# Expert rows loaded in quadrants and turned by VectorE in 32x32 blocks

### What is the reference?

```python
x = x + xattn(layernorm(x), ctx, ctx, ...)            # 32 x 128 tokens of 128, 16 heads, 77 keys
n = layernorm(x)                                      # then the expert part:
top_v, top_i = top_k(cosine(n @ Wp.T, sim) / temp, 2) # 2 of 8 experts for each token
gate = softmax(top_v)
h  = gelu(n @ W1[e] + b1[e])                          # 128 -> 512, float32
eo = h @ W2[e] + b2[e]                                # 512 -> 128
out = x + sum over the two experts of gate * eo
```

### What does the change do?

The rows of a tile come in four transfers, one for each block of 32 dimensions. Transfer b fills partitions 32b to 32b+31 with four pieces of 32 numbers each: rows i, 32+i, 64+i and 96+i of the tile, dimensions 32b to 32b+31. VectorE's `transpose`, which turns each 32x32 block in place, then gives the tile with dimensions on the partitions, straight from SBUF to SBUF. The turn on TensorE and the copy from PSUM are gone, and with them the semaphore between them. The 129th numbers come with the last transfer and now lie on partitions 96 to 127, in four columns; so `didx` is made by four operations on 32 partitions and one number each, where one operation on 128 partitions made it. `skip` holds four times as many columns, of 0 or 1, and the factor has moved into the four operations.

```diff
-        xt = sb("xt", [P, FRING, ROW])
+        xt = sb("xt", [P, FRING, BLOCKS, BLOCK + 1])      # BLOCK = 32, BLOCKS = 4
...
@@ load_tile, SyncE
-                after_tile(sp, FE["xtT_done"], j - FRING)
+                after_tile(sp, FE["xtT_ready"], j - FRING)
...
-                sp.dma_start(xt[:, r, :], lists[bass.ds(row, P), :]).then_inc(xt_loaded[r], 16)
+                for b in range(BLOCKS):
+                    n = BLOCK + (b == BLOCKS - 1)
+                    sp.dma_start(xt[b * BLOCK:(b + 1) * BLOCK, r, :, 0:n],
+                                 lists[bass.ds(row, P), b * BLOCK:b * BLOCK + n].rearrange("(a i) d -> i a d", i=BLOCK)
+                                 ).then_inc(xt_loaded[r], 16)
@@ tile, TensorE
-                if has(j, 2, N_TILES):
-                    r, q = m % 2, (m + 2) % FRING
-                    after_dma(pe, xt_loaded, j + 2, q)
-                    after_tile(pe, FE["xtT_ready"], j)
-                    nc.tensor.transpose(turned_rows(j + 2, r), xt[:, q, 0:D], identf[:, :]).then_inc(FE["xtT_done"], 1)
@@ table_rows, VectorE
-                nc.vector.tensor_scalar(skip[:, a:z], tabs[part][2][:, 0:z - a], iota_p[:, 0:1], float(SKIP), ALU.is_gt, ALU.mult
-                                        ).then_inc(skip_ready, 1)
+                nc.vector.tensor_tensor(skip[:, :, a:z], tabs[part][2][:, 0:z - a].unsqueeze(1).to_broadcast([P, BLOCKS, z - a]),
+                                        iota_b[:, :].unsqueeze(2).to_broadcast([P, BLOCKS, z - a]), ALU.is_gt).then_inc(skip_ready, 1)
@@ places, VectorE
-                nc.vector.tensor_tensor(didx[:, r:r + 1], xt[:, r, D:D + 1], skip[:, j:j + 1] if known(j) else
-                                        skip[:, bass.ds(j, 1)], ALU.add).then_inc(FE["didx_ready"], 1)
+                last = slice(P - BLOCK, P)
+                for a in range(BLOCKS):
+                    done = nc.vector.scalar_tensor_tensor(didx[a * BLOCK:(a + 1) * BLOCK, r:r + 1],
+                                                          skip[last, a, j:j + 1] if known(j) else skip[last, a, bass.ds(j, 1)],
+                                                          float(SKIP), xt[last, r, a, BLOCK:BLOCK + 1], ALU.mult, ALU.add)
+                done.then_inc(FE["didx_ready"], 1)
@@ tile, VectorE
-                    after_tile(dve, FE["xtT_done"], j + 3)
-                    nc.vector.tensor_copy(xtT[:, r, :], turned_rows(j + 3, r)).then_inc(FE["xtT_ready"], 1)
+                    q = (m + 3) % FRING
+                    after_dma(dve, xt_loaded, j + 3, q, 16 * BLOCKS)
+                    nc.vector.transpose(xtT[:, r, :].rearrange("p (a i) -> p a i", i=BLOCK), xt[:, q, :, 0:BLOCK]
+                                        ).then_inc(FE["xtT_ready"], 1)
```

More of the change, by code:

```diff
@@ L56, in xattn_moe_kernel @@
     FRING = 8
-    N_CONSTS = 16
+    N_CONSTS = 17
     N_ZEROS = 3
@@ L60, in xattn_moe_kernel @@
     AFTER = 3
+    BLOCK = 32
+    BLOCKS = D // BLOCK
     FFN_LOADS = 2 * NE + 1
@@ L95, in xattn_moe_kernel @@
         iota_p = sb("iota_p", [P, 1])
+        iota_b = sb("iota_b", [P, BLOCKS])
         dests = sb("dests", [P, NB, TOPK])
@@ L191, in xattn_moe_kernel @@
         again = sb("again", [P, P])
-        skip = sb("skip", [P, TT])
+        skip = sb("skip", [P, BLOCKS, TT])
         didx = sb("didx", [P, FRING], i32)
@@ L248, in xattn_moe_kernel @@
         returned = [sem(f"returned{r}") for r in range(FRING)]
-        fnames = "xtT_done xtT_ready didx_ready w1c_ready up_done h_ready act_ready down_done eo_ready paced".split()
+        fnames = "xtT_ready didx_ready w1c_ready up_done h_ready act_ready down_done eo_ready paced".split()
         FE = {n: sem(n) for n in fnames}
@@ L330, in pair @@
             return (ap[:, 2 * J:2 * J + 2, :] if known(J) else ap[:, bass.ds(J * 2, 2), :]).rearrange("p a n -> p (a n)")
-        def turned_rows(j, r):
-            return ps_s[:, 2 + r, 0:P] if known(j) and j < 2 else ps_t[:, r, 0:P]
         block = est.enter_context(nc.Block())
@@ L442, in _ @@
             nc.gpsimd.iota(list_base[:, :, :], [[0, PARTS], [REGION, NE]], base=P, channel_multiplier=0,
+                           allow_small_or_imprecise_dtypes=True).then_inc(consts, 1)
+            nc.gpsimd.iota(iota_b[:, :], [[BLOCK, BLOCKS]], base=BLOCK - P, channel_multiplier=1,
                            allow_small_or_imprecise_dtypes=True).then_inc(consts, 1)
```

### Where does the old version spend its time?

The page is one execution under the profiler, slowest core; times in us unless marked ns, Lnnn a source line. Parts: engine busy times, 40 slices in busy tenths (PEclk is TensorE's granted clock), DMA queues, the critical chain, the costliest instruction groups (busy, mean ns, idle before and its releaser), DMA issues.

```text
span 394.5 us, 14080 instructions
## 1 busy us (share of the span) xinstructions
PE 349.7 (89%) x3585; PEld 293.1 (74%) x3586; DVE 308.5 (78%) x1042; ACT 291.2 (74%) x851; POOL 250.9 (64%) x415
## 2 busy tenths in 40 slices
PE   7899999999999998999988898877977999989850
PEld 3477777777777877777766898767877999989850
DVE  6788989999999999999898775664543666565887
ACT  4899999999999998999887563544544666565662
POOL 6533477777777777777563578565666566656560
PEclk9999999999999999999999999998998999999995
DMA  3122303332233110300002122121221222229717
GB/s 89 43 79 76 84 25 95 98 98 63 65 97 98 44 37 30 100 22 24 30 22 65 43 70 70 56 62 49 64 61 55 61 68 68 69 67 268 221 32 213
DMA packets 42601, 29.39 MB, mean 74 GB/s; under 512 B 5459, under 2 KB 39327, under 8 KB 42544
## 3 DMA queue, kind: packets, MB, share of 16 engines
q1 hardware_dynamic: 35792, 18.99, 18.0%
q0 software_dynamic: 4320, 8.53, 6.1%
q10 hardware_dynamic: 2432, 1.18, 1.0%
HBM read 17.53 MB, written 11.62 MB: 74 GB/s over the span
## 4 chain that ended last, share of the span: by engine, by line
PE 69%; DVE 14%; issue 9%; POOL 2%; DVEq 2%; ACT 2%; DMA 1%; POOLq 0%; ACTq 0%
PE ps_s L755 18%; PE ps_s L766 16%; PE ps_t L646 10%; PE ps_s L630 5%; PE ps_o L657 4%; PE ps_s L620 4%; DVE mx L1339 3%; PE ps_o L727 2%; PE ps_x L716 2%; PE ps_x L677 2%; PE ps_t L748 2%; PE ps_o L665 1%; PE ps_o L671 1%; DVE gv L1434 1%; DMA lists<-rows,slots 1%
## 5 line engine op out<-in xcount | busy, mean ns | idle before, releaser
L582 POOL DMA_INDIRECT results<-eo,didx x71 | 69.4, 978 | 54.3 <-DVE didx L1686 29.4
L755 PE MATMUL ps_s<-xtT,w1c 128*128 128x128 f32 x568 | 78.6, 282 | 11.6 <-DVE xtT L1705 11.3
L755 PEld LDWEIGHTS ps_s<-xtT,w1c 128*128 128x128 f32 x568 | 70.6, 195 | 15.3 <-DVE xtT L1705 14.5
L766 PE MATMUL ps_s<-w2s,hT 128*128 x568 | 77.7, 281 | 0.9 <-ACT hT L1176 0.9
L457 POOL DMA_INDIRECT lists<-rows,slots x64 | 66.8, 1043 | 17.9 <-issue 15.5
L1074 ACT ACTIVATE pT<-ps_t 77x512 f32<-77x512 f32 x128 | 73.8, 593 | 1.9 <-PE ps_t L646 1.9
L646 PE MATMUL ps_t<-identf,pr 128*77 128x128 f32 x512 | 72.7, 275 | 1.0 <-ACT pT L1074 0.9
L1172 ACT ACTIVATE w1c<-w1s 128x512 f32 x71 | 44.7, 630 | 37.1 <-PE ps_s L755 30.1
L766 PEld LDWEIGHTS ps_s<-w2s,hT 128*128 128x128 f32 x568 | 70.7, 195 | 1.3 <-issue 1.1
L1176 ACT ACTIVATE hT<-h 128x512 f32<-128x512 f32 x71 | 44.6, 629 | 35.1 <-PE ps_s L766 21.0
L1723 DVE TENSOR_TENSOR h<-ps_s,b1T 128x512 f32<-128x512 f32 x71 | 49.0, 690 | 26.7 <-PE ps_s L755 23.3
(11 more groups left out here) (217 smaller groups left out, 609.1 us busy)
## 6 DMA issues: line engine op xcount, KB each, us to landing
xt<-lists SPq DMA_DIRECT2D x71, 66.0 KB
ys<-results SPq DMA_DIRECT2D x15, 256.0 KB, 3.6
xin<-in_x_dram SPq DMA_DIRECT2D x16, 128.0 KB
w1s<-in_L_ffn_W_dram SPq DMA_DIRECT2D x8, 256.0 KB
w2s<-in_L_ffn_W_dram SPq DMA_DIRECT2D x8, 256.0 KB
out_dram<-x SPq DMA_DIRECT2D x5, 256.0 KB, 4.5
cin<-in_ctx_dram SPq DMA_DIRECT2D x16, 77.0 KB
results<-eo,didx POOLq DMA_INDIRECT x71
```

What stands on the lines that cost most here:

```text
L582: nc.gpsimd.indirect_dma_start(results, bass.IndirectOffsetOnAxis(ap=didx[:, r:r + 1], axis=0), eo[:, r, :], None, bounds_check=TOPK * NTO ...
L755: last = nc.tensor.matmul(ps_s[:, r, c * P:(c + 1) * P], w1c[:, r, c * P:(c + 1) * P], xtT[:, r, :], start=True, stop=True)
L766: last = nc.tensor.matmul(ps_s[:, 2 + r, 0:D], hT[:, r, c * P:(c + 1) * P], w2s[:, bass.ds(e + c * D, D)], start=(c == 0), stop=(c == FC - 1))
```

### What were the times without the change?

| | |
|---|---|
| median of three runs | 395.01 us (393.11 to 397.93) |
| profiled execution | 396.25 us, span 394.5 us |
| PE busy | 349.7 us (89%) |
| DVE busy | 308.5 us (78%) |
| ACT busy | 291.2 us (74%) |
| POOL busy | 250.9 us (64%) |
| mean granted TensorE clock | 0.979 of full speed |
| chain that ended last | PE 69%, DVE 14%, issue 9% |
| first load of tile rows issued | 209.3 us |
| last copy of turned rows | 375.2 us |

### Did it help?

The kernel now needs 14.3% more time.

The changed kernel takes 452.83 us (median of ten runs, 450.65 to 454.17), the kernel before 396.34 us (median of ten) in the runs beside them: a ratio of 1.143, with a 95% interval of 1.1395 to 1.1465. That is 56.5 us more. The profiled execution has a span of 452.3 us at a mean granted clock of 0.955, where the one before has 394.5 us at 0.979.

What follows compares the result with a forecast made beforehand. The prediction took VectorE, at 1.86 to 2.06 us a tile, to set the pace of the expert tiles in place of TensorE. It summed 395 plus about 2 us to 397 us, range 388 to 406.

Steps and rivals of the forecast that it cites:

- four issues of 0.26 us: SyncE's issuing of a tile's rows: four issues of 0.26 us take 1.0 us a tile.
- the start and the last 20 us: The only parts expected to feel the transfers: the start, by about 1 us, and the crowded last 20 us.
- Eight slots of lead: Loads of tile rows: rows are asked for eight tiles ahead, so only the start and the last 20 us feel the transfers.
- The pieces: Transfers of tile rows: 512 pieces of 128 bytes a tile, 33 ns a packet, take 1.1 us on 16 engines.
- The compute side: Expert tiles: VectorE needs 1.86 to 2.06 us a tile, TensorE 1.79, so the pace passes to VectorE.
- about 2 us in the prediction's sum: Whole kernel: the net addition to 395 us that gave the forecast of 397 us.
- minus 3 to plus 11: Expert tiles with VectorE setting the pace: 0.04 us less to 0.16 more a tile, in us over 71 tiles.
- the turn taken off TensorE: Expert tiles: saves 0.11 us a tile, or 7.8 us over 71 tiles if TensorE sets the pace everywhere.
- The turn on VectorE: VectorE in the expert tiles: one 128x128 operation replaces the copy and was supposed to take about the same length.

### Why was the prediction wrong?

The prediction was 397 us in a range of 388 to 406, no change to speak of; the kernel took 452.83 us for 396.34 before.

- **The main cause: SyncE became the slowest engine of the expert tiles, by the number of transfers it has to issue.** With only this changed in the kernel before, that a tile's 128 whole rows come in four transfers, it took 451.35 us for 390.77, a ratio of 1.155 for 1.143 of the change: all of the loss and with none of the change's other parts. The other way round, the changed kernel with one transfer of 512 small pieces took 396.05 us for 390.77. (The products in this last kernel, and in those with whole rows in one transfer below, are of other numbers, as the rows are not placed in quadrants; only their times are of use.)
- **The step that failed** was that four issues of 0.26 us make 1.0 us a tile and stay under the pace of 1.90, so that only the start and the last 20 us would feel the transfers. It took the median length of an issue for its cost. In the changed kernel's trace an issue lasts 0.32 us and the next starts about 0.50 us after it began, since address arithmetic and pauses stand between, and about 0.77 us go to the checks and to reading each tile's row number: 2.79 us from tile to tile, for 1.0. With pauses whose cause is open, the loads of the tiles went out 3.15 us apart on average, 2.26 before. All tiles felt it and not only the first and last: the last turn of a tile came 56.5 us later, nearly all of the 57.8 us between the two profiled spans.
- **Eight slots of lead did not help.** The prediction leaned on rows being asked for eight tiles ahead. The ring of eight slots can hide the delay of a transfer, but not an issuer that is slower than its users. With the 128 whole rows of a tile in two transfers in the kernel before, SyncE never waited for a free slot among the tile loads, where it had 26.6 us of such waits with one, and the kernel took 410.80 us for 391.07.
- **The pieces** were put at 33 ns a packet, 1.1 us for 512, and judged harmless. Harmless was right: the changed kernel with one transfer of 512 pieces took 396.05 us, with one of 128 whole rows 396.55 us, with the same work beside them. The size was twice too large: the 33 ns came from packets of 469 bytes on average, and packets of 127 bytes measured 15 ns. The Trainium skill, on the page "Perfetto Trace Analysis", section "What 'DMA-bound' means", advises large descriptors when the issuing engine is the limit. Here the number of transfers counted: whole rows of 528 bytes in four transfers (451.35 us, ratio 1.155) were no faster than pieces of 128 bytes in four (452.83 us, ratio 1.143). Descriptors larger than 528 bytes were not tried.
- **The compute side** was sized rightly by tile. VectorE was put at 1.86 to 2.06 us a tile with four small operations, TensorE at 1.79 us without the turn. With whole rows loaded in one transfer and all else as changed, VectorE goes round in 1.91 us and the kernel took 396.55 us, 1.5% or 5.8 us more than before, for about 2 us in the prediction's sum and minus 3 to plus 11 in its bounds; with one operation for the indices in place of four, TensorE starts a tile after 1.79 us and the kernel took 388.75 us, 0.6% less than before. So the three extra operations cost 7.8 us (396.55 for 388.75). With one operation the kernel was 2.0 us faster than before, of the 7.8 us that the turn taken off TensorE was worth at the most by the prediction, 0.11 us on each of 71 tiles. Why so little of it was kept was not tried.
- **The turn on VectorE** was supposed to last as long as the copy: 309 ns for 281. The Trainium skill, page "VectorE: DVE Perf Modes", section "The three transpose paths", has 311 ns for a 128x128 turn on VectorE in bf16, and 32x32 blocks only; the trace shows the same length in float32.

### What carries over to other kernels?

Before a transfer is split, count what its issuing engine does for one round of the loop, from the start of one issue to the start of the next and with the reads of addresses, and compare it with the pace of the stage. The length of an issue alone misses more than half of it here (1.25 of 2.79 us), and a deep ring does not help an issuer that is too slow. If rows must land in another order, first look for a way to do it in one transfer, or let the operation that needs them take the order that one transfer gives. Neither was tried here with rows that land in quadrants, nor was a second engine that issues half of the loads.

### What was not expected of the hardware?

- The time of an issue hardly follows its rows or pieces. The first two issues, of 64 whole rows each, are of the kernel before with two issues a tile; the next two, of 128 whole rows, of the kernel before itself; the last, of 512 pieces, of the changed kernel with one issue a tile:

```profile
210.35 0.48 SPq L395 DMA_DIRECT2D xt<-lists  x1
211.02 0.47 SPq L395 DMA_DIRECT2D xt<-lists  x1
```

```profile
211.54 0.34 SPq L394 DMA_DIRECT2D xt<-lists  x1
212.64 0.34 SPq L394 DMA_DIRECT2D xt<-lists  x1
```

```profile
209.95 0.40 SPq L395 DMA_DIRECT2D xt<-lists  x1
```

  An issue of 64 rows held SyncE for 0.47 us, one of 128 rows for 0.34 us, one of 512 pieces for 0.40 us, one of 32 partitions with four pieces each for 0.32 us. With a tile in transfers of 64, 32 and 32 whole rows, the three issues take 0.48, 0.43 and 0.32 us, so two issues of 32 rows differ:

```profile
342.16 0.48 SPq L395
...
342.84 0.43 SPq L395
...
343.46 0.32 SPq L395
```

  The cause stays open.
- One load, with its row number, costs SyncE 1.10 us when nothing holds it up (211.54 to 212.64 in the rows of the kernel before above), two thirds of it outside the issue.
- Four operations of VectorE on 32 partitions and one number each take 0.60 us, one on 128 partitions 0.12 us: four such operations cost some five times one, though they write no more numbers.
